# A four-layer transformer-like block on one core: eight load buffers and identity matmuls in the last combine

### Which function is being tuned?

```python
x = _layernorm(x + _L0_attn_ref(x, ...))   # a gated convolution and an MLP, 8 x 256 tokens, D = 256
x = _layernorm(x + _L0_ffn_ref(x, ...))    # 32 experts, 4 of them per token
x = _layernorm(x + _L1_attn_ref(x, ...))   # 16 heads of 128
x = _layernorm(x + _L1_ffn_ref(x, ...))    # 16 experts, 4 per token, and a shared one

# inside _L1_ffn_ref
topk_weight, topk_idx = jax.lax.top_k(scores, TOP_K)          # TOP_K = 4
y = jnp.zeros_like(x)
for e in range(N_EXPERTS):
    w_e = jnp.sum(jnp.where(topk_idx == e, topk_weight, 0.0), axis=-1)
    y = y + w_e[:, None] * _glu_ffn(x, gate_up_weights[e], down_weights[e])
y = y + _glu_ffn(x, shared_gate_up, shared_down)
```

### What does the change do?

There are now eight buffers for the results of the tokens: the two `pl` and the first 1024 columns of the six expert-weight buffers `wg`. The last combine uses all eight (the first keeps to the two). A load of tile 8 or later waits until TensorE is done with the tile eight before it (`f_mm`). For an even tile TensorE adds the four results with four identity matmuls into PSUM. For an odd tile GpSimd first adds results 2 and 3 onto 0 and 1 (`half_sum`), and TensorE adds the remaining two. After four tiles VectorE adds the block's PSUM sums to `xt` in one instruction, then follow its statistics and its scaling. Several semaphores are merged or dropped (`pad_zero`, `e_a1`, `cb_1`/`cb_2`, the two sets of `scat`); the combine of the first expert layer keeps its additions.

```diff
+N_RES = 2 + NW
...
+                res = [p_[:] for p_ in pl] + [w_[:, 0:TOP_K * D].rearrange("p (k d) -> p k d", k=TOP_K) for w_ in wg]
...
+        def result(layer, t):
+            if layer == 0:
+                return (t, 1) if t < TT else (t % 2, t // 2)
+            i = t % N_RES
+            return i, t // N_RES + 1 + (NT // 2 - 1 if i < 2 else 1 if i < TT else 0)
...
             def results(layer, b):
                 for t in range(b * TT, (b + 1) * TT):
-                    n = NT * layer + t
-                    if n >= 2:
-                        sp.wait_ge(cb_dn[n % 2], n // 2)
-                    sp.dma_start(pl[n % 2][:].bitcast(U32), y_of[:, t]).then_inc(pl_in[n % 2], 16)
+                    i, _ = result(layer, t)
+                    if layer == 0 and t >= TT:
+                        sp.wait_ge(cb_dn[t % 2], t // 2)
+                    if layer == 1 and t >= N_RES:
+                        sp.wait_ge(f_mm, t - N_RES + 1)
+                    sp.dma_start(res[i].bitcast(U32), y_of[:, t]).then_inc(pl_in[i], 16)
...
             expert_rows(1)
+            def half_sum(t):
+                at, loads = result(1, t)
+                pool.wait_ge(pl_in[at], 16 * loads)
+                nc.gpsimd.tensor_tensor(res[at][:, 0:2], res[at][:, 0:2], res[at][:, 2:4], ALU.add).then_inc(cb_y[1], 1)
+
+            half_sum(1)
             for b in range(N_BLK):
-                combine(1, b * TT + 1)
-                if b:
-                    ln_pow(("f", b - 1))
-                combine(1, b * TT + 3)
-            ln_pow(("f", LAST))
+                half_sum(b * TT + 3)
+                if b < LAST:
+                    half_sum(b * TT + 5)
+                ln_pow(("f", b))
...
             expert_dve(1)
             for b in range(N_BLK):
-                combine(1, b * TT)
-                if b:
-                    ln_norm(("f", b - 1))
-                combine(1, b * TT + 2)
-                combined(dve, 1, b)
+                dve.wait_ge(f_mm, TT * (b + 1))
+                link(nc.vector.tensor_tensor(xb(b), tok_sum(2 * b), xb(b), ALU.add))
+                linked()
                 ln_stats(("f", b))
-            ln_norm(("f", LAST))
+                ln_norm(("f", b))
...
             expert_pe(1)
+            def result_sum(t):
+                at, loads = result(1, t)
+                pe.wait_ge(pl_in[at], 16 * loads)
+                if t % 2:
+                    pe.wait_ge(cb_y[1], NT + t // 2 + 1)
+                n = 2 if t % 2 else TOP_K
+                for k in range(n):
+                    mm = nc.tensor.matmul(ps[:, t // 2, tok_out(t)], ident[:], res[at][:, k], start=k == 0 and t % 2 == 0,
+                                          stop=k == n - 1, skip_group_check=True)
+                mm.then_inc(f_mm, 1)
+
+            pe.wait_ge(y_ev, sum(TILES))
+            for t in range(NT):
+                result_sum(t)
```

More of the change, by code:

```diff
@@ L257, in build_program @@
         r_lo = [sem("r1_lo"), sem("r2_lo")]
-        pad_zero = sem("pad_zero")
         xp_mm = sem("xp_mm")
@@ L293, in build_program @@
         slot_rdy = sem("slot_rdy")
-        scat = [[sem(f"scat{i}_{b}") for b in range(N_BLK)] for i in range(2)]
+        scat = [sem(f"scat{b}") for b in range(N_BLK)]
         g_dve = sem("g_dve")
@@ L310, in build_program @@
         e_sg = sem("e_sg")
-        e_a1 = sem("e_a1")
         mt_s = sem("mt_s")
@@ L321, in build_program @@
         att_lo = sem("att_lo")
-        pl_in = [sem("pl_in0"), sem("pl_in1")]
-        cb_1 = [sem("cb_1_0"), sem("cb_1_1")]
-        cb_2 = [sem("cb_2_0"), sem("cb_2_1")]
+        pl_in = [sem(f"pl_in{i}") for i in range(N_RES)]
+        cb_y = [sem("cb_y0"), sem("cb_y1")]
         cb_dn = [sem("cb_dn0"), sem("cb_dn1")]
+        f_mm = sem("f_mm")
         tx_mm = sem("tx_mm")
@@ L565, in scatter @@
                         pool.indirect_dma_start(xs, bass.IndirectOffsetOnAxis(ap=slots[:, i, k:k + 1], axis=0),
-                                                xt[:, i].bitcast(U32), None).then_inc(scat[layer][b], 16)
+                                                xt[:, i].bitcast(U32), None).then_inc(scat[b], 16)
             def expert_rows(layer):
@@ L587, in expert_rows @@
                 for b in range(N_BLK):
-                    pool.wait_ge(scat[layer][b], 16 * TT * TOP_K)
+                    pool.wait_ge(scat[b], (layer + 1) * 16 * TT * TOP_K)
                 if not layer:
@@ L599, in combine @@
                 n = NT * layer + t
[L600 to L605, removed]
+                at, loads = result(layer, t)
+                i, y = n % 2, res[at]
+                pool.wait_ge(pl_in[at], 16 * loads)
+                nc.gpsimd.tensor_tensor(y[:, 0:2], y[:, 0:2], y[:, 2:4], ALU.add).then_inc(cb_y[i], 1)
+                pool.wait_ge(cb_y[i], n // 2 * 2 + 1)
+                nc.gpsimd.tensor_tensor(y[:, 0], y[:, 0], y[:, 1], ALU.add).then_inc(cb_y[i], 1)
+                pool.wait_ge(cb_y[i], n // 2 * 2 + 2)
                 nc.gpsimd.tensor_tensor(xt[:, t, 0:D], xt[:, t, 0:D], y[:, 0], ALU.add).then_inc(cb_dn[i], 1)
@@ L658, in _ @@
             expert_rows(1)
-            for b in range(N_BLK):
-                combine(1, b * TT + 1)
-                if b:
-                    ln_pow(("f", b - 1))
-                combine(1, b * TT + 3)
-            ln_pow(("f", LAST))
+            def half_sum(t):
+                at, loads = result(1, t)
+                pool.wait_ge(pl_in[at], 16 * loads)
+                nc.gpsimd.tensor_tensor(res[at][:, 0:2], res[at][:, 0:2], res[at][:, 2:4], ALU.add).then_inc(cb_y[1], 1)
+            half_sum(1)
+            for b in range(N_BLK):
+                half_sum(b * TT + 3)
+                if b < LAST:
+                    half_sum(b * TT + 5)
+                ln_pow(("f", b))
         @block.scalar
@@ L907, in _ @@
             for i in range(2):
-                nc.vector.memset(xp[i][:, :, 0:TAPS - 1], 0.0).then_inc(pad_zero, 1)
+                nc.vector.memset(xp[i][:, :, 0:TAPS - 1], 0.0).then_inc(const_set, 1)
             def mix_split_lo(c):
@@ L943, in taps @@
                 if n == 0:
-                    dve.wait_ge(pad_zero, 2)
+                    dve.wait_ge(const_set, 6)
                     dve.wait_ge(const_in, N_CONST * 16)
@@ L1167, in tile_prod @@
                 if layer == 0:
-                    nc.vector.tensor_tensor(av[g % 2][:, 0:I0], gate[:, 0:I0], up[:, 0:I0], ALU.mult).then_inc(e_a1, 1)
+                    nc.vector.tensor_tensor(av[g % 2][:, 0:I0], gate[:, 0:I0], up[:, 0:I0], ALU.mult)
                     nc.vector.scalar_tensor_tensor(out=av[g % 2][:, I0:n], in0=gate[:, I0:n], scalar=SMALL, in1=up[:, I0:n],
@@ L1219, in combine @@
                 n = NT * layer + t
[L1220 to L1225, removed]
+                at, loads = result(layer, t)
+                i, y = n % 2, res[at]
+                dve.wait_ge(pl_in[at], 16 * loads)
+                nc.vector.tensor_tensor(y[:, 0:2], y[:, 0:2], y[:, 2:4], ALU.add).then_inc(cb_y[i], 1)
+                dve.wait_ge(cb_y[i], n // 2 * 2 + 1)
+                nc.vector.tensor_tensor(y[:, 0], y[:, 0], y[:, 1], ALU.add).then_inc(cb_y[i], 1)
+                dve.wait_ge(cb_y[i], n // 2 * 2 + 2)
                 nc.vector.tensor_tensor(xt[:, t, 0:D], xt[:, t, 0:D], y[:, 0], ALU.add).then_inc(cb_dn[i], 1)
@@ L1337, in sh_sum @@
                 dve.wait_ge(s_dn, N_SH * (q + 1))
-                dve.wait_ge(scat[1][q], 16 * TT * TOP_K)
+                dve.wait_ge(scat[q], 2 * 16 * TT * TOP_K)
                 nc.vector.tensor_tensor(xb(q), tok_sum(0), xb(q), ALU.add).then_inc(s_ev, 1)
```

### What did one profiled run look like?

How to read it: one execution, slowest core, us unless ns; L and a number is a source line. 1 busy time by engine, 2 the same in 40 slices (tenths; PEclk the granted TensorE clock), 3 DMA queues, 4 the chain that set the end, 5 groups by cost and what they waited for, 6 DMA issues and landing times.

```text
span 1532.6 us, 22798 instructions
## 1 busy us (share of the span) xinstructions
PE 1266.4 (83%) x7196; PEld 1014.4 (66%) x7196; DVE 905.6 (59%) x2590; ACT 633.8 (41%) x1609; POOL 623.1 (41%) x602
## 2 busy tenths in 40 slices
PE   4697877269999997499999999899996899999920
PEld 3586776146665654398998989798985666666610
DVE  3556755335554544478788888888785444444434
ACT  5434421023443333165665656565562233333300
POOL 0321425757766764400031012605104517777634
PEclk9798988579999999699999999999998999999965
DMA  3100001469999996300001000201001529999945
GB/s 110 57 1 1 33 26 59 159 245 359 366 358 346 348 343 215 110 1 1 1 28 39 1 2 28 69 1 59 12 1 58 177 68 324 331 334 328 323 129 163
DMA packets 75238, 215.08 MB, mean 140 GB/s; under 512 B 13936, under 2 KB 35056, under 8 KB 75120
## 3 DMA queue, kind: packets, MB, share of 16 engines
q1 hardware_dynamic: 50160, 147.25, 27.2%
q0 software_dynamic: 22848, 64.28, 12.6%
q10 hardware_dynamic: 2112, 2.10, 0.4%
HBM read 170.97 MB, written 42.60 MB: 139 GB/s over the span
## 4 chain that ended last, share of the span: by engine, by line
PE 56%; DVE 12%; POOL 9%; DMA 9%; issue 8%; ACT 6%; SPq 0%; POOLq 0%; DVEq 0%; ACTq 0%
PE ps L437 29%; PE ps L1504 11%; PE ps L1527 7%; DMA xg<-xs,xix 4%; POOL xs L565 3%; PE ps L1590 3%; DMA pl<-ys 3%; PE ps L1493 2%; POOL ys L583 2%; PE ps L1516 2%; POOL xg L577 1%; ACT pr L824 1%; DVE cacc L950 1%; DVE smx L1239 1%; DVE xt L992 1%
## 5 line engine op out<-in xcount | busy, mean ns | idle before, releaser
L1504 PE MATMUL ps<-wg,xts 128*128 128x448 f32 (+1 forms) x696 | 296.6, 509 | 0.3 <-issue 0.3
L577 POOL DMA_INDIRECT xg<-xs,xix x174 | 167.8, 964 | 66.5 <-issue 51.2
L1527 PE MATMUL ps<-wg,ats 112*128 112x256 f32 (+1 forms) x696 | 191.4, 398 | 2.0 <-DVE ats L1180 1.0
L1527 PEld LDWEIGHTS ps<-wg,ats 112*128 112x128 f32 (+1 forms) x696 | 118.5, 190 | 97.2 <-DVE ats L1180 87.7
L565 POOL DMA_INDIRECT xs<-xt,slots x128 | 130.8, 1022 | 95.4 <-DVE slots L1077 58.1
L540 POOL TENSOR_TENSOR rstd<-vin,half_c 128x4 f32<-128x4 f32 x16 | 17.5, 1092 | 357.7 <-DVE vin L986 357.7
L1180 DVE COPY ats<-ps 112x256 f32<-112x256 f32 (+1 forms) x174 | 73.5, 422 | 139.8 <-PE ps L1516 139.8
L583 POOL DMA_INDIRECT ys<-pl,yix x116 | 118.0, 1017 | 76.9 <-ACT pl L785 36.7
L770 ACT ACTIVATE sg<-ps 128x224 f32<-128x224 f32 (+1 forms) x174 | 59.1, 339 | 183.2 <-PE ps L1504 183.2
L824 ACT ACTIVATE pr<-ps,smx 128x256 f32<-128x256 f32 x256 | 117.6, 478 | 1.9 <-DVE smx L1241 1.7
L1504 PEld LDWEIGHTS ps<-wg,xts 128*128 128x128 f32 x696 | 106.1, 192 | 1.6 <-issue 1.3
(11 more groups left out here) (237 smaller groups left out, 3578.3 us busy)
## 6 DMA issues: line engine op xcount, KB each, us to landing
wg<-in_moe SPq DMA_DIRECT2D x95, 704.0 KB, 6.4
wg<-in_moe SPq DMA_DIRECT2D x79, 608.0 KB, 5.7
pl<-ys SPq DMA_DIRECT2D x32, 512.0 KB, 3.9
pl<-in_w_att SPq DMA_DIRECT2D x10, 512.0 KB, 7.9
mraw<-in_w_mix SPq DMA_DIRECT2D x7, 512.0 KB, 4.7
xg<-xs,xix POOLq DMA_INDIRECT x174, 5.2
xt<-in_x SPq DMA_DIRECT2D x4, 512.0 KB, 5.9
xs<-xt,slots POOLq DMA_INDIRECT x128, 2.5
```

The source lines that it names most:

```text
L577: pool.indirect_dma_start(xg[g % NX][:].bitcast(U32), None, xs, bass.IndirectOffsetOnAxis(ap=xix[:, j:j + 1], axis=0)).then_inc(xg_in[g % ...
L1504: mm = nc.tensor.matmul(ps[:, 2 + g % 2, 0:n], xts[g % 2][:, c], wg[g % NW][:, c * n:(c + 1) * n], start=c == 0, stop=c == DC - 1, skip_gr ...
L1527: mm = nc.tensor.matmul(ps[:, 6 + g % 2, 0:D], ats[g % 2][0:n, k], wg[g % NW][0:n, o + k * D:o + (k + 1) * D], start=k == 0, stop=k == 1, ...
```

### What were the times without the change?

| | before |
|---|---|
| median of 3 runs | 1533.56 us (1529.54 to 1540.19) |
| profiled execution, its own time | 1534.41 us |
| span of its profile | 1532.6 us |
| mean granted TensorE clock | 0.918 |
| PE, DVE, ACT, POOL busy | 83%, 59%, 41%, 41% |
| last expert result put into the DMA queue | 1465.9 us |
| first load of the last combine issued | 1468.8 us |
| last block's store issued | 1529.2 us |

### Faster or slower?

Run time went down by 1.2%.

| | before | after |
|---|---|---|
| median | 1531.72 us (4 runs, 1529.54 to 1540.19) | 1514.67 us (4 runs, 1514.55 to 1514.95) |
| profiled execution, its own time | 1534.41 us | 1514.95 us |
| span | 1532.6 us | 1513.0 us |
| last expert matmul group starts | 1464.0 us | 1464.3 us |
| tail: from there to the end of the span | 68.6 us | 48.7 us |

The ratio after to before, taken from the means of the runs, is 0.9879, with a 95% interval of 0.984 to 0.9918: the change made the kernel faster by 0.8 to 1.6%. The two traces enter the tail 0.3 us apart; the span is 19.6 us shorter, the tail 19.9.

The account below looks back on a forecast made before the run. The latency of the last combine's load-and-addition loop was taken to bind, not the transfers. Last load at 1498.5 plus 12 us of ending gave a span of 1510.5, 22 us less; predicted time 1512.5 us, between 1506 and 1525.

Parts of the forecast that it names:

- The loop binds, not the transfers: Last combine, final 60 us: latency of load plus additions, 6.7 us for two tiles, sets the pace, not DMA transfers.
- The sixteenth load lands at 1498.5: Last combine: with eight buffers the last tile's load lands at 1498.5 us instead of 1521.6.
- The expected spacing of 1.48 us between loads: Last combine: loads follow 1.48 us apart, putting the sixteenth about 22.2 us behind the first, at 1495.3 before stores.
- the three block stores expected beside the loads: Last combine: three block stores of the same size run during the loads and add up to 4.4 us.
- From the last load to the end, 12 us: End of kernel: the 11.0 us of before plus about 1 us, put at 12 us after the sixteenth load.
- 1 us for a changed last addition: Ending: two small GpSimd additions become two matmuls and one wide VectorE addition, about 1 us more.
- TensorE keeps up at full clock: Last combine: a pair's six matmuls take at most 3.4 us, near the 3.0 us of its loads.
- a half clock at the start costs 1 to 3 us: Start of the last combine: TensorE returns from a 9 us pause at half clock, losing 1 to 3 us.
- 7 were expected: Start of the last combine: some 7 us of TensorE at half clock, made up while the loads continue.
- the 3.4 allowed for: Last combine: upper limit in us for a pair's six matmuls at full clock, at most 0.57 us each.
- its span of 1510.5 us: Whole kernel: last load at 1498.5 plus 12 us of ending, 22 us less than before.
- The way to slower, TensorE at half clock throughout: Last combine: waits between tiles hold the clock at half; a pair costs up to 6.8 us, the time is 1538 us.

### Why was the prediction right, and which of its terms was off?

The change made the kernel faster by 17 us in the medians (1531.72 to 1514.67; ratio of the means 0.9879, interval 0.984 to 0.9918); forecast were 1512.5 us and a range of 1506 to 1525.

**Main cause.** Before, a load of four results per token waited until the tile two before it was folded in, so that load latency and additions stood in one loop of 6.7 us a pair. Eight buffers break it. With eight buffers and the old additions, the time from the last expert matmuls to the end fell from 68.6 to 54.4 us, 14.2 of the 19.9 us that the whole change takes from that stretch. TensorE's sums, with the wide addition and the order of instructions that come with them, bring the other 5.7 us, and only on top of the buffers: with two buffers they made the stretch 8.7 us longer (77.3).

**The loop binds, not the transfers: right.** After the change the loads run at about 350 GB/s without a gap; in the loop of before they came to 206 GB/s from 1490 to 1510.

**The sixteenth load lands at 1498.5: near, for a mixed reason.** It landed at 1496.0. The expected spacing of 1.48 us between loads held (3.0 us from one odd tile's half sum to the next); of the three block stores expected beside the loads, one (issued at 1489.4) ran in time to share the DMA with them.

**From the last load to the end, 12 us: this step missed.** It was 17.0 us (1496.0 to 1513.0). The prediction took the ending of before, plus 1 us for a changed last addition, as if the last block were waiting for its load only. From the first addition on tile 15 to the end it did take 11.8 us; missing were 5.2 us of waiting ahead of that addition (1496.0 to 1501.2). The limit had moved to the chain of VectorE: addition 1.2, statistics 2.0, wait for the power 1.2, scaling; the block additions start at 1481.60, 1489.25, 1496.84 and 1503.73, while the four loads of a block need 5.9. A block took 7.6 us because its scaling took 3.28 us instead of 1.38 beside GpSimd's half sums. With the half sums left out, and results 2 and 3 of the odd tiles with them, the scaling took 1.38 us and the whole stretch from the last expert matmuls 44.3 us, 4.4 us less; there the last block waited for its load again, and 10.5 us followed. The delay of VectorE reached tile 15 through GpSimd, which had that tile's half sum behind the power of the block before, and the power waits for VectorE's statistics; the matmuls that follow the half sum ended 0.17 us after VectorE was free for the last block. It was luck that half of this error of 5 us was made good by the loads being 2.5 us early.

**TensorE keeps up at full clock, and a half clock at the start costs 1 to 3 us: right as far as one trace each shows.** The granted clock was 0.50 until some 6 us after the first sum began, where 7 were expected, and 1.00 from 1480 to 1496; six matmuls of a pair took about 2.75 us at 1.00, less than the 3.4 allowed for. With identity matmuls filling TensorE's pause, the clock stayed at 1.00 and the stretch was 2.4 us shorter (46.3), 1.0 us of it by the first block's sums being ready sooner; the rest was not foreseen, and by the durations it comes from fewer half sums meeting a scaling, which no run separates. The sum had no term for this loss: from its span of 1510.5 us to the time of 1512.5 it adds 2.0 us, no more than the about 1.9 us by which the device time exceeds the span. A second fall of the clock, between 1496 and 1500, was not foreseen either and did not delay the end. The Trainium skill's page "TensorE: Matmul & The Clock Gate" says in its Part 1, "The HAM clock gate (the "warmup" mystery)", that the array stands at the lower of its two clocks by default and that activity releases it; the trace agrees (0.50 when the sums began, 1.00 later, and 1.00 throughout with the pause filled).

**The way to slower, TensorE at half clock throughout: didn't come about.** It shows where the load loop is kept: with two buffers the clock swung between 0.50 and 1.00, four matmul records mostly took 2.05 us instead of 1.10, and a pair of tiles 7.74 us instead of 6.72.

**Left out of the sum:** the four buffers of the first combine. They take 3.2 us from it (19.8 to 16.6), and the attention behind it was 2.4 us shorter than in the first trace of before. But the first experts began 0.6 us later, and the two expert stages were 2.3 and 3.0 us longer, so that both traces reach the last expert matmuls within 0.3 us. The prediction had put all of this at nothing, and that it cancelled is luck. The expert stages varied by 4 to 5 us among traces of kernels with these four buffers; whether the buffers have a part in it was not settled.

### What carries over to other kernels?

When a loop of load and work is cut by more buffers, the next limit is in the stage behind it: work out its period per block, in the order in which each engine has its instructions, and not only the moment of the last load. Offloading to another engine pays after the buffers and can cost before them. Durations of VectorE and GpSimd taken from stretches where the other is idle don't always add up where both work in SBUF: look in the trace for one operation in both surroundings.

### What did the runs show of the hardware?

VectorE's scaling of a block is four instructions of 0.41 us, together 1.38 us when GpSimd is quiet. Beside GpSimd's additions each of them lasted about as long as the GpSimd instruction at its side. In the kernel after (timeline of short windows of VectorE, in the first block):

```profile
1486.05 1.36 DVE L1008 TENSOR_SCALAR xt<-xt,mv,rstd 128x256 f32<-128x256 f32 x1 [1.16 <-POOL rstd L549]
...
1487.33 1.35 DVE L1008 TENSOR_SCALAR xt<-xt,mv,rstd 128x256 f32<-128x256 f32 x1
```

The half sums of GpSimd ran from 1486.00 for 1.25 us and from 1487.22 for 1.31 us, so both scalings began 0.05 to 0.1 us behind one and ended 0.1 to 0.2 us behind it; the other two, with GpSimd quiet, took 0.72 us together. One half sum beside a block's scaling cost 0.94 us (2.32), two 1.9 us (3.28), and with the old additions in eight buffers four GpSimd instructions, two of them of 0.72 us, cost 2.8 us (4.22). The Trainium skill, page "SBUF — State Buffer", section "Who interferes with whom", has the pair of SBUF ports that VectorE and GpSimd share as an exclusive lock held for a whole instruction, `tensor_scalar` among the operations that can take it, in a mode that uses both ports; the trace agrees in the length of the wait (0.41 to 1.36 us), while whether the scalings ran in that mode no run here shows. The same section says that an addition with both inputs in SBUF contends with GpSimd's reads, and the run with old additions agrees: 0.83 us instead of 0.43 on VectorE, 1.25 instead of 0.73 on GpSimd. VectorE's statistics, with one input in SBUF, were not lengthened in that run: 1.41 us beside GpSimd's additions, as alone. The section also says that DMA never contends with a compute engine; with the half sums left out, the scaling stood at 1.38 us while the loads ran at 358 GB/s.
